# Two cross attentions on one core: row-strip scores, fewer query products, and three unread matmuls per batch

## The chip, the core and the metric

One core of a Trainium2 chip runs the whole program in one launch. The metric is the device time of a run in microseconds (us), the median of several. TensorE's two clock levels are 1.2 and 2.4 GHz; the profile gives the granted clock as a share of the upper one.

## The reference, cut to what matters

Two transformer layers over 64 sequences of 32 rows, width 128. Each layer begins with a cross attention (16 heads of 8) from the 32 rows to a context of 257 rows of width 64, then a self attention, then routed experts. The cross attention, of which there are two (x0 with biases, x1 without):

```python
qh = (q @ Wq + bq).reshape(B, LQ, 16, 8).transpose(0, 2, 1, 3)
kh = (k @ Wk + bk).reshape(B, LKV, 16, 8).transpose(0, 2, 1, 3)
vh = (v @ Wv + bv).reshape(B, LKV, 16, 8).transpose(0, 2, 1, 3)
attn = softmax(einsum('bhqd,bhkd->bhqk', qh, kh) / sqrt(8))
out = einsum('bhqk,bhkd->bhqd', attn, vh)     # then @ Wo + bo, added to x
```

## The kernel before

A tile is 128 rows of x, four batches (b = 0 to 3) of 32 rows; there are 16 tiles and so 64 batches in each cross attention. Every engine has its own queue, written out by hand in `cross_attention`, with semaphores between them; the loop `tiles` runs two tiles per turn.

For a batch, TensorE makes the scores of 16 heads in four products (`score`, L572): group j of four heads has a stationary operand `qbd`, 128 rows by 4 heads x 32 queries, in which each head's 8 rows hold its queries and all others are zero, and streams the 257 columns of the keys `KT`. Every fp32 product is two passes, each with its own weight load. VectorE takes the maxima of two groups at a time (`maximum`, L495), ScalarE the exponentials with their sums (L428), VectorE transposes the probabilities in blocks of 32x32 (`turn`, L503, two groups at a time), and TensorE multiplies them with the values (`weigh`, L591, 32 products of 32 columns on four column strips). Key 257 and the reciprocal sums go by another way: GpSimd multiplies them into `spread` (L346, L351) and TensorE adds them with two products (`spread_rows`, L602, L603). `finish` and `update` on VectorE join the parts of a tile; `output` (L608) is the product with Wo.

For the tile after, `project` (L558, L559) makes keys and values of two batches per turn from a context that GpSimd splits in a high and a low part (`split_high`, `split_low`, L198, L204); ScalarE copies them out of PSUM one by one (`key_copies`, `value_copies`), VectorE transposes the values (L464), and ScalarE and GpSimd spread them into the blocks `VB` (`spread_values`, L408, L299: three quarters of a half tile on ScalarE, one on GpSimd). GpSimd also builds `qbd` (`queries`, L307), one batch at a time, 128x512. TensorE's order for a batch n is: scores of n, spread rows of n-2, weigh of n-1, one `project` of the next tile.

Of the kernel before, what the change touches and what calls it, by code (L numbers as in the profile page):

```python
# [12 lines left out]
P = 128  # L13
D = 128
# [7 lines left out]
G, J = 4, 4  # L22
EPS = 1e-5
ACT_QUADS, POOL_QUADS = (0, 1, 2), (3,)
# [142 lines left out]
class CrossBuffers:  # L167


    def __init__(self, nc, cx):  # L170
        sb = lambda n, sh, d=F32: cx.enter_context(nc.sbuf_tensor(f"cross_{n}", sh, d))
        self.whi, self.wlo = sb("whi", [P, 3, D], F32R), sb("wlo", [P, 3, D], F32R)
        self.ctx_raw = sb("ctx_raw", [P, BT, KVP])
        self.ctx_hl = [sb(f"ctx_hl{n}", [P, BT, KVP], F32R) for n in range(2)]
        self.VB = [sb(f"vb{n}", [P, BT * 256 // 32, J, G, DH]) for n in range(2)]
        self.zero = sb("zero", [P, 1])


def cross_semaphores(nc, cx, name):
    names = ("ctx_loaded", "w_split", "ctx_split", "q_mm", "q_ready", "qbd_ready", "pair_scored",  # L180
             "max_ready", "exp_done", "p_transposed", "rsum_ready", "spread_ready", "pv_done", "rl_done", "concat_step",
             "concat_ready", "out_mm", "x_updated", "k_mm", "k_ready", "v_mm", "v_copied", "v256_ready",
             "v_turned", "v_act", "v_pool", "xb_ready")
    return {n: cx.enter_context(nc.semaphore(f"{name}_{n}")) for n in names}
# [10 lines left out]
def split_high(nc, pool, s, B, t, p):  # L195
    pool.wait_ge(s["ctx_loaded"], 32 * t + 32)
    wait(pool, s["k_mm"], 4 * (t - 1))
# [41 lines left out]
def cross_attention(nc, cx, norms, name, X, XNT, con, W, s, B):  # L239
# [7 lines left out]
    NA = len(ACT_QUADS)  # L247
    KB = 256 // 32
    with ExitStack() as mem:
# [9 lines left out]
        VS = sb("vs", [P, BT * KB, J * DH])  # L259
        v256 = [sb(f"v256{n}", [P, BT]) for n in range(2)]  # L260
        probs = [sb(f"probs{n}", [P, J, KV]) for n in range(2)]
        probsT = [sb(f"probsT{n}", [P, J, 256]) for n in range(2)]
        nmax = [sb(f"nmax{n}", [P, J]) for n in range(2)]
        sums = [sb(f"sums{n}", [P, J]) for n in range(2)]
        rsum = [sb(f"rsum{n}", [P, J]) for n in range(2)]
        spread = [sb(f"spread{n}", [P, 2, J, G, DH]) for n in range(2)]
# [3 lines left out]
        pj = [ps(f"pj{n}", [P, 512]) for n in range(2)]  # L270
        oacc = [ps(f"oacc{n}", [P, 512]) for n in range(2)]
        oacc_v, oacc_last, oacc_rsum, xo = ([o[:, k * P:(k + 1) * P] for o in oacc] for k in range(4))
        block = mem.enter_context(nc.Block())

# [9 lines left out]

        @block.sync
        def _(sp):
            load_context(sp, s, B, W, 1)
            with sp.Fori(2, T) as t:
                load_context(sp, s, B, W, t)

        @block.gpsimd
        def _(pool):
            def spread_values(t, p, h, quadrants=POOL_QUADS):

                wait(pool, s["pv_done"], 4 * (t - 1))
                for g in quadrants:
                    r = slice(32 * g, 32 * g + 32)
                    pool.wait_ge(s["v_turned"], 2 * t + h + 1)
                    nc.gpsimd.tensor_tensor(VB[p][r, 2 * h * KB:2 * (h + 1) * KB, :, g, :].rearrange("p k j d -> p (k j) d"),  # L299
                                            VS[r, 2 * h * KB:2 * (h + 1) * KB, :].rearrange("p k (j d) -> p (k j) d", j=J),  # L300
                                            zero[r, :].unsqueeze(2).broadcast_to([32, 2 * KB * J, DH]),
                                            ALU.add).then_inc(s["v_pool"], 1)

            def queries(t, p, b):
# [15 lines left out]
            for h in range(2):  # L320
                wait(pool, s["v_pool"], h)
                spread_values(0, 0, h)

            def tile(t, p, first, last):
                splits = not (isinstance(t, int) and t + 2 >= T)
                for b in range(BT):
# [3 lines left out]

                    if b == 0 and first:
                        pool.wait_ge(s["v_pool"], 2)
                    elif b == 0:
                        pool.wait_ge(s["qbd_ready"], 4 * t + 4)
                    elif b == 1 and not last:
                        pool.wait_ge(s["qbd_ready"], 4 * t + 6)
                    elif b == 1:
                        pool.wait_ge(s["v_pool"], 2 * t + 2)
                    elif b == 2 and splits:
                        pool.wait_ge(s["ctx_split"], 2 * t + 5)  # L340
                    elif b == 3 and not last:
                        pool.wait_ge(s["v_pool"], 2 * t + 3)
                    else:
                        pool.wait_ge(s["spread_ready"], 2 * n)
                    pool.wait_ge(s["exp_done"], 4 * n + 4)
                    nc.gpsimd.tensor_tensor(  # L346
                        spread[q][:, 0], con["rowmask"].rearrange("p (j g d) -> p j (g d)", j=J, g=G),
                        probs[q][:, :, KV - 1:KV].broadcast_to([P, J, G * DH]), ALU.mult).then_inc(s["spread_ready"], 1)
                    pool.wait_ge(s["rsum_ready"], n + 1)
                    pool.wait_ge(s["spread_ready"], 2 * n + 1)  # L350
                    nc.gpsimd.tensor_tensor(  # L351
                        spread[q][:, 1], con["rowmask"].rearrange("p (j g d) -> p j (g d)", j=J, g=G),
                        rsum[q][:, :].unsqueeze(2).broadcast_to([P, J, G * DH]), ALU.mult).then_inc(s["spread_ready"], 1)
                    if b == 0 and not first:
                        pool.wait_ge(s["spread_ready"], 2 * n + 2)
                        spread_values(t, p, 1)
                        if not last:
                            pool.wait_ge(s["v_pool"], 2 * t + 2)
                    if b in (0, 3) and not last:
                        c = 0 if b == 0 else 2  # L360
                        pool.wait_ge(s["spread_ready"], 2 * n + 2)
                        queries(t + 1, 1 - p, c)
                        pool.wait_ge(s["qbd_ready"], 4 * t + 5 + c)
                        queries(t + 1, 1 - p, c + 1)
                    if b in (1, 2) and splits:
                        pool.wait_ge(s["spread_ready"], 2 * n + 2)
                        if b == 1:
                            split_high(nc, pool, s, B, t + 2, p)
                        else:
                            split_low(nc, pool, s, B, t + 2, p)  # L370
                            pool.wait_ge(s["ctx_split"], 2 * t + 6)
                    if b == 2 and not last:
                        if not splits:
                            pool.wait_ge(s["spread_ready"], 2 * n + 2)
                        spread_values(t + 1, 1 - p, 0)
# [3 lines left out]
        def _(act):  # L379
            W["wait"](act)  # L380

            def key_copies(t, p, h):

                wait(act, s["pair_scored"], 8 * (t - 1))
                for c in (2 * h, 2 * h + 1):
                    act.wait_ge(s["k_mm"], 4 * t + c + 1)
                    nc.scalar.activation(KT[p][:, c, :], pj[c % 2][:, 0:KVP], ACT.Identity,
                                         bias=bias[:, 1:2] if biased else 0.0).then_inc(s["k_ready"], 1)

            def value_copies(t, p, h):  # L390

                wait(act, s["v_turned"], 2 * (t - 1) + h + 1)
                for c in (2 * h, 2 * h + 1):
                    act.wait_ge(s["v_mm"], 4 * t + c + 1)
                    nc.scalar.activation(VT[:, c, :], pj[c % 2][:, 0:256], ACT.Identity,
                                         bias=bias[:, 2:3] if biased else 0.0).then_inc(s["v_copied"], 1)
                if h == 1:
                    wait(act, s["concat_ready"], t - 1)
                    nc.scalar.activation(v256[p][:, :], pj[1][:, 300:300 + BT], ACT.Identity,
                                         bias=bias[:, 3:4] if biased else 0.0).then_inc(s["v256_ready"], 1)  # L400

            def spread_values(t, p, h, quadrants=ACT_QUADS):

                wait(act, s["pv_done"], 4 * (t - 1))
                act.wait_ge(s["v_turned"], 2 * t + h + 1)
                for g in quadrants:
                    r = slice(32 * g, 32 * g + 32)
                    nc.scalar.copy(VB[p][r, 2 * h * KB:2 * (h + 1) * KB, :, g, :].rearrange("p k j d -> p (k j) d"),  # L408
                                          VS[r, 2 * h * KB:2 * (h + 1) * KB, :].rearrange("p k (j d) -> p (k j) d", j=J)
                                   ).then_inc(s["v_act"], 1)  # L410


            nc.scalar.activation(table[:, :], con["positive"], ACT.Exp, scale=-1.0)
            for h in range(2):
                value_copies(0, 0, h)
                key_copies(0, 0, h)
# [1418 lines left out]
```

## Time and profile before

| | |
|---|---|
| median of 3 runs | 1138.14 us (1135.7 to 1138.61) |
| the profiled execution | 1137.67 us |
| its span, first to last instruction | 1135.9 us |
| mean granted clock | 0.91 |
| first cross attention, first scores to last update | 32.85 to 297.5 us |
| second cross attention | 626.51 to 889.3 us |
| busy share of the span | TensorE 81%, VectorE 69%, GpSimd 58%, ScalarE 56% |

The two cross attentions are 527 us of the 1136, so a share over the whole span says little of them. "Busy" of TensorE is time with a matmul in flight; matmuls overlap. In rows of the trace PE is TensorE's matmuls, PEld its weight loads, DVE VectorE, ACT ScalarE, POOL GpSimd; L572 is line 572 of the kernel.

### The profile page before, as it was taken

The numbers are of one execution on the slowest core, as the hardware profiler recorded it, in microseconds if no ns is written. First come the engines' busy times: TensorE is split into PE (matmuls) and PEld (weight loads), VectorE is DVE, ScalarE is ACT, GpSimd is POOL, SyncE is SP. The second block draws the span as 40 slices with busy tenths as digits, with TensorE's granted clock in tenths as the row PEclk, the third lists the DMA queues.
The fourth block names the chain that finished last, engine by engine and source line by source line (L and its number), as shares of the span: only waits on it lengthen the run. The fifth ranks groups of instructions, "written<-read, shape, count | busy, mean of one in ns | idle before, by whom it ended". The sixth has DMA issues, their size and how long they took to land. (4 is left out here: it accounts for less than half of the span.)

```text
span 1135.9 us, 39968 instructions
## 1 busy us (share of the span) xinstructions
PE 919.1 (81%) x14428; PEld 791.6 (70%) x14429; DVE 787.8 (69%) x1782; ACT 638.2 (56%) x2010; POOL 653.8 (58%) x717
## 2 busy tenths in 40 slices
PE   2799999999689999796993899998999445549983
PEld 1678877788578889654992788787877334439872
DVE  6678788878677777653647688887888664566544
ACT  2788988888534444342422788888888321214330
POOL 4888888888222222134752888888887132027772
PEclk9899999999899999976996899999999776559996
DMA  7111111110400000010125110111110000101124
GB/s 225 35 26 39 37 31 25 37 37 2 168 2 1 0 0 0 1 38 14 49 77 220 44 37 24 37 37 30 26 37 3 2 1 1 37 17 49 51 47 134
DMA packets 24521, 47.67 MB, mean 42 GB/s; under 512 B 4800, under 2 KB 16576, under 8 KB 23808
## 3 DMA queue, kind: packets, MB, share of 16 engines
q1 hardware_dynamic: 20480, 38.56, 11.3%
q0 software_dynamic: 3968, 8.13, 2.6%
q8 instruction: 46, 0.75, 0.3%
q14 instruction: 27, 0.22, 0.1%
HBM read 39.47 MB, written 7.21 MB: 41 GB/s over the span
## 5 line engine op out<-in xcount | busy, mean ns | idle before, releaser
L428 ACT ACTIVATE x_probs<-x_sc,x_nmax 128x257 f32<-128x257 f32 x512 | 236.0, 474 | 66.8 <-DVE x_nmax L495 64.3
L572 PE MATMUL x_sc<-x_kt,x_qbd 128*128 128x257 f32 x1024 | 252.5, 390 | 4.3 <-ACT x_probs L428 2.8
L503 DVE STREAM_TRANSPOSE x_probsT<-x_probs 128x512 f32<-128x512 f32 x256 | 179.5, 701 | 82.5 <-ACT x_probs L428 79.3
L572 PEld LDWEIGHTS x_sc<-x_kt,x_qbd 128*128 128x128 f32 x1024 | 179.2, 191 | 39.0 <-ACT x_probs L428 13.4
L495 DVE TENSOR_REDUCE x_nmax<-x_sc 128x2 f32<-128x514 f32 x256 | 164.8, 673 | 22.9 <-PE x_sc L572 22.2
L307 POOL TENSOR_TENSOR x_qbd<-x_qt,consts 128x512 f32<-128x512 f32 x128 | 136.1, 1063 | 41.5 <-DVE x_qt L449 11.1
L408 ACT COPY cross_vb<-x_vs 32x512 f32<-32x512 f32 x192 | 117.4, 611 | 3.2
L591 PE MATMUL x_oacc<-x_probsT,cross_vb 128*32 128x32 f32 x8192 | 98.0, 199 | 11.2 <-DVE x_probsT L503 10.5
L428 ACT ACTIVATION_READ_ACCUMULATOR x_probs<-x_sc,x_nmax 128x1 f32 x512 | 103.9, 203 | 0.0
L1226 POOL DMA_INDIRECT f_rows<-inbox,source x62 | 63.8, 1030 | 69.4 <-POOLq L962 48.5
L558 PE MATMUL x_pj<-cross_ctx_hl,cross_whi 128*128 128x258 f32 x256 | 81.6, 340 | 25.9 <-POOL cross_ctx_hl L204 23.9
L1271 PE MATMUL f_u<-f_xT,f_wt 128*128 128x128 f32 x744 | 101.6, 289 | 0.2
L591 PEld LDWEIGHTS x_oacc<-x_probsT,cross_vb 128*32 128x32 f32 x8192 | 84.1, 110 | 21.2 <-DVE x_probsT L503 13.3
L1271 PEld LDWEIGHTS f_u<-f_xT,f_wt 128*128 128x128 f32 x744 | 93.1, 201 | 3.5 <-issue 1.9
L885 ACT ACTIVATE a_q<-a_pj,a_bqk 128x128 f32<-128x128 f32 x128 | 36.4, 367 | 83.5 <-PE a_pj L708 83.4
L204 POOL TENSOR_TENSOR cross_ctx_hl<-cross_ctx_raw,cross_ctx_hl 64x1032 fp32r<-64x1032 f32 x32 | 76.1, 2379 | 4.6 <-POOL x_spread L351 4.0
L1231 POOL DMA_INDIRECT f_outbox<-f_rows,target x62 | 62.5, 1009 | 19.3 <-issue 16.8
L558 PEld LDWEIGHTS x_pj<-cross_ctx_hl,cross_whi 128*128 128x128 f32 x256 | 48.6, 190 | 34.4 <-issue 16.8
L346 POOL TENSOR_TENSOR x_spread<-consts,x_probs 128x128 f32<-128x128 f32 x128 | 52.0, 406 | 34.5 <-ACT x_probs L428 16.9
L299 POOL TENSOR_TENSOR cross_vb<-x_vs,cross_zero 32x512 f32<-32x512 f32 x64 | 66.4, 1037 | 9.1 <-POOL x_spread L351 3.0
L708 PEld LDWEIGHTS a_pj<-xnt,a_wqk 128*128 128x128 f32 x512 | 60.8, 191 | 15.2 <-issue 12.1
L708 PE MATMUL a_pj<-xnt,a_wqk 128*128 (+1 forms) x512 | 68.3, 282 | 2.3 <-PEq L73 1.2
(227 smaller groups left out, 1847.8 us busy)
## 6 DMA issues: line engine op xcount, KB each, us to landing
cross_ctx_raw<-in_ctx SPq DMA_DIRECT2D x64, 258.0 KB, 3.8
w<-in_f_w SPq DMA_DIRECT2D x1, 3456.0 KB, 12.9
w<-in_f_w SPq DMA_DIRECT2D x1, 3072.0 KB, 10.6
inbox<-rows SPq DMA_DIRECT2D x2, 1024.0 KB, 4.5
rows<-f_outbox SPq DMA_DIRECT2D x8, 256.0 KB, 4.1
w<-in_f_w SPq DMA_DIRECT2D x1, 1728.0 KB, 18.6
w<-in_f_w SPq DMA_DIRECT2D x1, 1536.0 KB, 13.9
x<-in_x SPq DMA_DIRECT2D x2, 512.0 KB, 4.6
```

What stands on the lines that cost most here:

```text
L204: nc.gpsimd.tensor_tensor(B.ctx_hl[p][CW:P, :, :], B.ctx_raw[CW:P, :, :], B.ctx_hl[p][CW:P, :, :].bitcast(F32), ALU.subtract).then_inc(s[" ...
L299: nc.gpsimd.tensor_tensor(VB[p][r, 2 * h * KB:2 * (h + 1) * KB, :, g, :].rearrange("p k j d -> p (k j) d"), VS[r, 2 * h * KB:2 * (h + 1) * ...
L307: nc.gpsimd.tensor_tensor(qbd[p][:, b, :, :], QT[:, ds(P * t + S * b, S)].unsqueeze(1).broadcast_to([P, J * G, S]), con["qmask"].unsqueeze ...
L408: nc.scalar.copy(VB[p][r, 2 * h * KB:2 * (h + 1) * KB, :, g, :].rearrange("p k j d -> p (k j) d"), VS[r, 2 * h * KB:2 * (h + 1) * KB, :].r ...
L428: nc.scalar.activation(probs[q][:, j, :], sc[j // 2][:, j % 2, 0:KV], ACT.Exp, bias=nmax[q][:, j:j + 1], accum_out=sums[q][:, j:j + 1]).th ...
L495: nc.vector.tensor_reduce(nmax[q][:, 2 * h:2 * h + 2], sc[h][:, :, 0:KV], AX.X, ALU.max, negate=True).then_inc(s["max_ready"], 1)
L503: nc.vector.transpose(probsT[q][:, 2 * h:2 * h + 2, :], probs[q][:, 2 * h:2 * h + 2, 0:256]).then_inc(s["p_transposed"], 1)
L558: nc.tensor.matmul(pj[c % 2][:, 0:KVP], whi[:, what, :], ctx_hl[p][:, c, :], start=True, stop=False)
L572: last = nc.tensor.matmul(sc[j // 2][:, j % 2, 0:KV], qbd[p][:, b, G * j:G * (j + 1), :], KT[p][:, b, 0:KV], start=True, stop=True)
L591: last = nc.tensor.matmul(oacc_v[p][32 * j:32 * j + 32, cols], VB[p][:, KB * b + kb, j, :, :], probsT[q][:, j, 32 * kb:32 * kb + 32], star ...
L708: last = nc.tensor.matmul(pj[m % 2][:, c * P:(c + 1) * P], wqk[:, m % 2, w * P:(w + 1) * P], xt, start=True, stop=True)
L1271: last = nc.tensor.matmul(u[p][:, c * P:(c + 1) * P], wt[p][:, 0, j, c * P:(c + 1) * P], xT[p][:, :], start=True, stop=True)
```

## The change

- Scores: `qbd` keeps 4 heads x 32 queries per batch, the same columns for each quarter of 32 rows, and one multiply makes it for a whole tile. A product takes one quarter (32 rows of `qbd` and of `KT`), groups 0 and 1 in a first pair, 2 and 3 in a second; each writes a bank of its own.
- The roles of the two head indices in `VB`, `spread`, `wo` and the value weights are exchanged to fit. ScalarE spreads two quarters of a half tile and GpSimd two.
- TensorE's order for batch n: first pair of n, (in b = 0 the output of tile t-2), weigh and spread rows of n-2, second pair of n, `project`, and three full 128x128 products into a part of PSUM that nobody reads before it is overwritten.
- VectorE turns all four groups at once, after the first maximum of the next batch; `finish` and `update` come later in a tile. ScalarE copies two batches of keys or values at once; `pj` is one tensor of two banks.
- GpSimd's first queries wait for the first quarter of `QT` alone; some of its waits on itself are gone.

```diff
-        qbd = [sb(f"qbd{n}", [P, BT, J * G, S]) for n in range(2)]
+        qbd = [sb(f"qbd{n}", [P, BT, J, S]) for n in range(2)]
...
-            def queries(t, p, b):
+            def queries(t, p):
                 wait(pool, s["pair_scored"], 8 * (t - 1))
                 nc.gpsimd.tensor_tensor(
-                    qbd[p][:, b, :, :],
-                    QT[:, ds(P * t + S * b, S)].unsqueeze(1).broadcast_to([P, J * G, S]),
-                    con["qmask"].unsqueeze(2).broadcast_to([P, J * G, S]), ALU.mult).then_inc(s["qbd_ready"], 1)
-            pool.wait_ge(s["q_ready"], 4)
-            for b in range(BT):
-                wait(pool, s["qbd_ready"], b)
-                queries(0, 0, b)
-            pool.wait_ge(s["qbd_ready"], 4)
+                    qbd[p][:, :, :, :],
+                    QT[:, ds(P * t, P)].rearrange("p (b q) -> p b q", b=BT).unsqueeze(2).broadcast_to([P, BT, J, S]),
+                    con["qmask"].unsqueeze(1).unsqueeze(3).broadcast_to([P, BT, J, S]),
+                    ALU.mult).then_inc(s["qbd_ready"], 1)
+            pool.wait_ge(s["q_ready"], 1)
+            queries(0, 0)
+            pool.wait_ge(s["qbd_ready"], 1)
...
+                    if b == 0 and not last:
+                        queries(t + 1, 1 - p)
+                    if b == 0 and splits:
+                        split_high(nc, pool, s, B, t + 2, p)
+                    if b == 1 and splits:
+                        pool.wait_ge(s["spread_ready"], 2 * n + 2)
+                        split_low(nc, pool, s, B, t + 2, p)
+                        pool.wait_ge(s["ctx_split"], 2 * t + 6)
+                    if b >= 2 and not last:
+                        pool.wait_ge(s["spread_ready"], 2 * n + 2)
+                        spread_values(t + 1, 1 - p, b - 2)
...
             def tile(t, p, first, last):                      # VectorE
...
                     maximum(n, b % 2, 0)
+                    if not begins:
+                        inverse(n - 1, 1 - b % 2)
+                        turn(n - 1, 1 - b % 2)
                     maximum(n, b % 2, 1)
-                    turn(n, b % 2, 0)
...
+            def score(t, p, b, h):
...
+                wait(pe, s["exp_done"], 4 * (n - 1) + 2 * h + 2)
+                for g in (2 * h, 2 * h + 1):
+                    last = nc.tensor.matmul(sc[h][:, g % 2, 0:KV], qbd[p][quarter[g], b, :, :], KT[p][quarter[g], b, 0:KV],
                                             start=True, stop=True)
...
+            def keep_active(bank):
+                for _ in range(3):
+                    nc.tensor.matmul(xo[bank], wq[:, :], con["ident"], start=True, stop=True)
...
             def tile(t, p, first, last):                      # TensorE
                 for b in range(BT):
-                    score(t, p, b)
+                    score(t, p, b, 0)
+                    if b == 0 and not early(t, 2):
+                        output(t - 2, p)
                     if b >= 2:
-                        spread_rows(t, p, b - 2)
+                        weigh(t, p, b - 2)
                     elif not first:
-                        spread_rows(t - 1, 1 - p, b + 2)
-                    if b == 2 and not first:
-                        output(t - 1, 1 - p)
-                    if b > 0:
-                        weigh(t, p, b - 1)
-                    elif not first:
-                        weigh(t - 1, 1 - p, 3)
+                        weigh(t - 1, 1 - p, b + 2)
+                    score(t, p, b, 1)
                     if not last:
                         project(t + 1, 1 - p, b // 2, 1 - b % 2)
+                    keep_active(p if b >= 2 else 1 - p)
```

## Rows read from the trace of the kernel before

**Rows 1.** Busy time of each engine over ten tiles; columns as headed.

```profile
core 0: us, PE busy (x) PEld busy (x) DVE busy (x) ACT busy (x) POOL busy (x), PEclk, DMA share, GB/s
87.18:250.67 163.49, 152.15 (x3296) 129.88 (x3283) 131.51 (x276) 144.98 (x480) 137.74 (x160) 1.00 0.13 33
```

**Rows 2.** Waits of those ten tiles: total us, times, longest.

```profile
PE x_pj L558 <- POOL cross_ctx_hl L204: 4.4, 6, 1.0
...
POOL x_qbd L307 <- POOL x_qbd L307: 3.5, 19, 0.2
```

**Rows 3.** GpSimd's groups there: form and count | busy us, mean ns | idle before.

```profile
L307 POOL TENSOR_TENSOR x_qbd<-x_qt,consts 128x512 f32<-128x512 f32 x40 | 41.9, 1048 | 8.3 <-POOL x_qbd L307 3.5 <-POOL cross_vb L299 2.5 <-POOL x_spread L351 1.7
L204 POOL TENSOR_TENSOR cross_ctx_hl<-cross_ctx_raw,cross_ctx_hl 64x1032 fp32r<-64x1032 f32 x10 | 23.8, 2382 | 1.6 <-POOL x_spread L351 1.6
L299 POOL TENSOR_TENSOR cross_vb<-x_vs,cross_zero 32x512 f32<-32x512 f32 x20 | 20.7, 1037 | 3.2 <-POOL x_spread L351 2.0 <-POOL cross_ctx_hl L204 0.8
L198 POOL TENSOR_TENSOR cross_ctx_hl<-cross_ctx_raw,cross_zero 128x1032 fp32r<-128x1032 f32 x10 | 19.1, 1906 | 2.6 <-POOL x_spread L351 2.6
L346 POOL TENSOR_TENSOR x_spread<-consts,x_probs 128x128 f32<-128x128 f32 x40 | 16.2, 406 | 6.8 <-POOL x_qbd L307 3.2 <-POOL cross_ctx_hl L198 1.5 <-POOL cross_vb L299 1.3
L351 POOL TENSOR_TENSOR x_spread<-consts,x_rsum 128x128 f32<-128x128 f32 x40 | 16.0, 399 | 3.1
```

**Rows 4.** Three groups of ScalarE and VectorE in the same ten tiles.

```profile
L408 ACT COPY cross_vb<-x_vs 32x512 f32<-32x512 f32 x60 | 36.7, 611 | 1.0
...
L503 DVE STREAM_TRANSPOSE x_probsT<-x_probs 128x512 f32<-128x512 f32 x82 | 57.5, 701 | 28.9 <-ACT x_probs L428 28.0 <-PE x_oacc L591 0.4
L495 DVE TENSOR_REDUCE x_nmax<-x_sc 128x2 f32<-128x514 f32 x82 | 52.1, 671 | 2.1 <-PE x_sc L572 1.9
```

**Rows 5.** Weight loads of one batch, by time: start us, us, engine, line.

```profile
153.88 0.30 PEld L603 LDWEIGHTS x_oacc<-consts,x_spread 128*128 128x128 f32 x2
154.24 0.67 PEld L591 LDWEIGHTS x_oacc<-x_probsT,cross_vb 128*32 128x32 f32 x64
154.96 0.19 PEld L558 LDWEIGHTS x_pj<-cross_ctx_hl,cross_whi 128*128 128x128 f32 x1
```

**Rows 6.** Matmuls of three batches of that stage, by time.

```profile
155.43 0.28 PE L559 MATMUL x_pj<-cross_ctx_hl,cross_wlo 128*128 128x258 f32 x1
...
160.27 0.17 PE L562 MATMUL x_pj<-cross_ctx_hl,cross_whi 128*128 128x4 f32 x1
...
160.41 0.46 PE L572 MATMUL x_sc<-x_kt,x_qbd 128*128 128x257 f32 x1
...
171.76 1.91 PE L572 MATMUL x_sc<-x_kt,x_qbd 128*128 128x257 f32 x8
```

**Rows 7.** Matmuls around a product on 32 rows in the self attention.

```profile
336.85 0.61 PE L708 MATMUL a_pj<-xnt,a_wqk 128*128 x4
...
337.39 1.14 PE L740 MATMUL a_z<-a_pT,a_rows 32*128 32x512 f32 x8
...
338.46 2.05 PE L708 MATMUL a_pj<-xnt,a_wqk 128*128 x16
```

**Rows 8.** Scores of batches 0, 1 and 63 of the first stage.

```profile
32.85 1.90 PE L572 MATMUL x_sc<-x_kt,x_qbd 128*128 128x257 f32 x8
40.55 0.58 PE L558 MATMUL x_pj<-cross_ctx_hl,cross_whi 128*128 128x258 f32 x1 [5.80 <-POOL cross_ctx_hl L204]
...
41.57 2.99 PE L572 MATMUL x_sc<-x_kt,x_qbd 128*128 128x257 f32 x8
...
288.60 1.98 PE L572 MATMUL x_sc<-x_kt,x_qbd 128*128 128x257 f32 x8 [0.62 <-ACT x_probs L428]
```

**Rows 9.** Scores of batches 0, 1 and 63 of the second stage.

```profile
626.51 1.90 PE L572 MATMUL x_sc<-x_kt,x_qbd 128*128 128x257 f32 x8
...
633.62 3.63 PE L572 MATMUL x_sc<-x_kt,x_qbd 128*128 128x257 f32 x8
...
880.31 1.98 PE L572 MATMUL x_sc<-x_kt,x_qbd 128*128 128x257 f32 x8 [0.62 <-ACT x_probs L428]
```

**Rows 10.** Busy time of each engine behind the first stage's idle stretch, columns as in group 1.

```profile
36.96:43.79 6.83, 3.24 (x10) 2.78 (x11) 1.75 (x4) 3.04 (x11) 6.33 (x6) 0.50 0.26 68
```

More of the change, by code:

```diff
@@ L22 @@
 G, J = 4, 4
+KB = 256 // 32
 EPS = 1e-5
-ACT_QUADS, POOL_QUADS = (0, 1, 2), (3,)
 def wait(eng, sem, value):
@@ L269, in cross_attention @@
         sc = [ps(f"sc{n}", [P, 2, 512]) for n in range(2)]
-        pj = [ps(f"pj{n}", [P, 512]) for n in range(2)]
+        pj = ps("pj", [P, 2, 512])
         oacc = [ps(f"oacc{n}", [P, 512]) for n in range(2)]
@@ L273, in cross_attention @@
         block = mem.enter_context(nc.Block())
+        quarter = [slice(32 * k, 32 * k + 32) for k in range(4)]
+        q_banks = [sc[0][:, 0, :], sc[0][:, 1, :], sc[1][:, 0, :], sc[1][:, 1, :]]
         def tiles(eng, tile):
@@ L283, in tiles, with block_of @@
             tile(T - 1, 1, False, True)
+        early = lambda t, n: isinstance(t, int) and t < n
+        def block_of(p, m, j):
+            r, c = quarter[j], slice(2 * m * KB, 2 * (m + 1) * KB)
+            return (VB[p][r, c, :, j, :].rearrange("p k g d -> p (k g) d"),
+                    VS[r, c, :].rearrange("p k (g d) -> p (k g) d", g=G))
         @block.sync
@@ L319, in _ @@
             pool.wait_ge(s["ctx_split"], 4)
-            for h in range(2):
-                wait(pool, s["v_pool"], h)
-                spread_values(0, 0, h)
+            for m in range(2):
+                spread_values(0, 0, m)
             def tile(t, p, first, last):
@@ L329, in tile @@
                     wait(pool, s["rl_done"], n - 1)
[L331 to L344, printed above, removed]
@@ L372, in tile @@
[L372 to L375, printed above, removed]
+                        spread[q][:, 1], con["rowmask"].rearrange("p (g c) -> p g c", g=G),
+                        rsum[q][:, :].unsqueeze(2).broadcast_to([P, G, J * DH]), ALU.mult).then_inc(s["spread_ready"], 1)
+                    if b == 0 and not last:
+                        if first:
+                            pool.wait_ge(s["q_ready"], 4)
+                        queries(t + 1, 1 - p)
@@ L380, in _, with key_copies @@
             W["wait"](act)
-            def key_copies(t, p, h):
+            def key_copies(t, p, m):
                 wait(act, s["pair_scored"], 8 * (t - 1))
[L385 to L397, printed above, removed]
+                act.wait_ge(s["k_mm"], 2 * t + m + 1)
+                nc.scalar.activation(KT[p][:, 2 * m:2 * m + 2, :], pj[:, :, 0:KVP], ACT.Identity,
+                                     bias=bias[:, 1:2] if biased else 0.0).then_inc(s["k_ready"], 1)
@@ L420, in tile @@
+            nc.scalar.activation(table[:, :], con["positive"], ACT.Exp, scale=-1.0)
+            for m in range(2):
+                value_copies(0, 0, m)
+                key_copies(0, 0, m)
+            for m in range(2):
+                for j in range(2):
+                    spread_values(0, 0, m, j)
             def tile(t, p, first, last):
@@ L541, in _ @@
             W["wait"](pe)
-            for c in range(4):
-                nc.tensor.matmul([sc[0][:, 0, :], sc[0][:, 1, :], sc[1][:, 0, :], sc[1][:, 1, :]][c],
-                                 wq[:, :], XNT[:, 512 * c:512 * (c + 1)], start=True, stop=True).then_inc(s["q_mm"], 1)
-            pe.wait_ge(s["w_split"], 2)
-            def project(t, p, h, what):
-                pe.wait_ge(s["ctx_split"], 2 * t + 2)
-                for c in (2 * h, 2 * h + 1):
-                    if what == 0:
-                        pe.wait_ge(s["v_copied"], 4 * t + c + 1)
-                        if c == 3:
-                            pe.wait_ge(s["v256_ready"], t + 1)
-                    else:
-                        wait(pe, s["k_ready"], 4 * t + c - 1)
-                    nc.tensor.matmul(pj[c % 2][:, 0:KVP], whi[:, what, :], ctx_hl[p][:, c, :], start=True, stop=False)
-                    last = nc.tensor.matmul(pj[c % 2][:, 0:KVP], wlo[:, what, :], ctx_hl[p][:, c, :], start=False, stop=True)
-                    if what == 1 and c == BT - 1:
-                        lk = ctx_hl[p][:, :, KV - 1]
-                        nc.tensor.matmul(pj[1][:, 300:300 + BT], whi[:, 2, :], lk, start=True, stop=False)
-                        last = nc.tensor.matmul(pj[1][:, 300:300 + BT], wlo[:, 2, :], lk, start=False, stop=True)
-                    last.then_inc(s["v_mm"] if what else s["k_mm"], 1)
@@ L566, in score, with query @@
-            def score(t, p, b):
-                n = 4 * t + b
-                pe.wait_ge(s["qbd_ready"], n + 1)
-                pe.wait_ge(s["k_ready"], n + 1)
-                for j in range(J):
-                    wait(pe, s["exp_done"], 4 * (n - 1) + j + 1)
-                    last = nc.tensor.matmul(sc[j // 2][:, j % 2, 0:KV],
-                                            qbd[p][:, b, G * j:G * (j + 1), :], KT[p][:, b, 0:KV],
+            def query(c):
+                nc.tensor.matmul(q_banks[c], wq[:, :], XNT[:, 512 * c:512 * (c + 1)], start=True,
+                                 stop=True).then_inc(s["q_mm"], 1)
@@ new lines, in project @@
+            def project(t, p, m, what):
+                pe.wait_ge(s["ctx_split"], 2 * t + 2)
+                if what == 1:
+                    wait(pe, s["k_ready"], 2 * t + m)
+                else:
+                    pe.wait_ge(s["v_copied"], 2 * t + m + 1)
+                    if m == 1:
+                        pe.wait_ge(s["v256_ready"], t + 1)
+                for h in range(2):
+                    moving = ctx_hl[p][:, 2 * m + h, :]
+                    nc.tensor.matmul(pj[:, h, 0:KVP], whi[:, what, :], moving, start=True, stop=False)
+                    last = nc.tensor.matmul(pj[:, h, 0:KVP], wlo[:, what, :], moving, start=False, stop=True)
+                if what == 1 and m == 1:
+                    moving = ctx_hl[p][:, :, KV - 1]
+                    nc.tensor.matmul(pj[:, 1, 300:300 + BT], whi[:, 2, :], moving, start=True, stop=False)
+                    last = nc.tensor.matmul(pj[:, 1, 300:300 + BT], wlo[:, 2, :], moving, start=False, stop=True)
+                last.then_inc(s["v_mm" if what else "k_mm"], 1)
@@ L1782 @@
     }
-    rows = np.array([(J * g + j) * DH + d for j in range(J) for g in range(G) for d in range(DH)])
+    turned = np.array([(J * g + j) * DH + d for j in range(J) for g in range(G) for d in range(DH)])
     arrays = {
```

228 lines of the change are left out of this document (98 added, 130 removed).

## The prediction

> **What bounds the kernel now.** I read the page first. Its busy shares leave every engine room over the span, and the chain that ended last lies in the expert stages and says nothing about the cross attentions, so I went to those by themselves. Ten tiles of the first one (from the start of a GpSimd multiply, L346, to the same multiply forty batches later) take 163.49 us, 16.35 a tile, at a granted clock of 1.00 [rows 1]. There all engines look busy: TensorE 152.2, ScalarE 145.0, GpSimd 137.7, VectorE 131.5.
>
> Which of them sets the 16.35 is read from the waits of the same stretch [rows 2]. TensorE waits for GpSimd's split context (L204), up to 1.0 us at a time. GpSimd's long entries name its own previous instruction, at most 0.2 us each time. Its six groups add up to 137.7 us [rows 3]; the other 25.75 us, over 160 instructions, are 0.16 us each. GpSimd runs its queue without a hole: it is the bound. TensorE's 93% is time with a matmul in flight, not need: its parts below add up to 14.5 a tile.
>
> **The change part by part, in time per tile (four batches).**
>
> GpSimd. The queries were four multiplies of 128x512 a tile and become one of the same size: 3 x 1.048 = 3.14 less. The value blocks go from two to four instructions of 1.037: 2.07 more. The rest stays: eight spreads, 4 x (0.406 + 0.399) = 3.22, and the splits, 1.91 + 2.38 [rows 3]. New sum 3.22 + 1.05 + 1.91 + 2.38 + 4.15 = 12.7. The pauses: 15 instructions at 0.16 give 2.4; where an instruction follows without a long wait on its own queue the pause is 0.08 (L351 behind L346, 3.1 over 40), so 1.2 below. Some half of them still wait, I take 2.0: 14.7 a tile, between 13.9 and 15.1.
>
> ScalarE and VectorE. Two value copies of 0.611 a tile leave ScalarE [rows 4], and its projection copies halve in number at double width: 14.5 - 1.2 = 13.3 or less. VectorE's eight transposes of 0.701 become four of double width; no row has that width, it lies between 0.70 (the width is free) and 1.40 (nothing gained), and I take the 1.40: 13.15 as before. The loop between the two (transpose 1.40, second maximum 0.67, two exponentials and the reciprocal about 1.2) is 3.3 a batch, and finish and the value transpose delay it by some 1.1 once a tile: 14.3. All of this stays under what follows, so it is costed at nothing; it would count only if TensorE's queue fell to 14.3 or less.
>
> TensorE. Its parts now, from batches in which it did not wait [rows 5, 6]: project 0.59 from its first load to the place of the next product (154.96 to 155.43 + 0.12), eight score passes 1.74 ((1.91 - 0.38) / 7 = 0.2186 each), spread rows 0.47 (two loads of 0.11 ahead of 153.99, then 0.25 to the next load), weigh 0.72 (154.24 to 154.96). That is 3.52 a batch, 14.1 a tile; with the two odd products (160.27 to 160.41) and the output, 14.5.
>
> What a pair of products on 32 rows costs isn't in this stage, but in the self attention: four products on 32 rows by 512 columns, L740 [rows 7]. The previous matmul starts at 337.18 (end 337.46 less 0.28), theirs at 337.39, the next full one at 338.46. So the group takes 1.07 from its first load to the next group's first load, in which each row strip streams only its own two passes: 512 columns are 2 x 0.435 by proportion to 257 in 0.2186. The four do run side by side. The 0.20 that is left over is the first load, which isn't hidden, and the array emptying before the next kind of product; and the group's first load comes 0.21 behind the last full matmul, where two full ones are 0.11 apart ((2.05 - 0.28 - 0.11) / 15). With 257 columns a pair so takes 0.20 + 2 x 0.2186 = 0.64. Its bounds are 0.44 (nothing left over) and 1.07 (four passes one behind the other); I take the row, which has the same kind of product.
>
> The new order is pair, weigh, spread rows, pair, project, three full products. It changes the kind of product five times a batch, where the old one did twice. The spread rows now follow weigh, so their first load shows: three loads of 0.11 and then 0.25 to the next kind's load (153.99 to 154.24), 0.58. The three full products are six passes at 0.11, the last followed by 0.21: 0.76 (0 below, if TensorE would have waited there anyway). In one batch of four the output stands between the pair and weigh: two loads, a stream and the emptying, 0.43. Sum of a batch: 0.64 + 0.72 + 0.58 + 0.64 + 0.59 + 0.76 = 3.93; of a tile: 15.72 + 0.14 + 0.43 = 16.3. The scores give back 0.46 a batch, the spread rows' exposed load takes 0.11 of it, and the three products take 0.76 in a queue that no longer waits for GpSimd. So TensorE takes GpSimd's place as the bound, at GpSimd's old pace: 16.3 against 16.35.
>
> Does TensorE wait in the new order? The next scores need exponentials that end about 2 us after the second pair (maximum 0.67, exponentials 1.2); the first of them are done when TensorE, after project and the full products (1.35), gets there, and the second pair comes 3.9 later. Weigh now runs two batches behind. The output needs finish, which ends about 1.8 behind the second pair; TensorE comes at 0.59 + 0.76 + 0.64 = 1.99. I count no waits; what they would cost is a rival.
>
> The starts of the stages. GpSimd makes four query multiplies ahead of the split of tile 1, and TensorE idles 5.80 us for that split [rows 8], after which half the clock is granted for 6.83 us [rows 10]; the second stage begins alike [rows 9]. Now one multiply stands there, and it starts after the first quarter of the queries, so the split is no longer the last to come. The second scores wait for the first exponentials instead. ScalarE has four value copies ahead of those instead of six, 1.2 us less than the old 3.7; by that the second scores start about 4.1 us behind the first, where the rows have 8.72 (32.85 to 41.57) and 7.11 (626.51 to 633.62). Then come batches of 3.4 (the loop above; nothing is weighed yet), 3.9 and 4.1.
>
> The sum, from the first to the last scores of a stage: 4.1 + 3.4 + 3.9 + 4.1 for tile 0, 15.9 for tile 1 (no output yet), 13 x 16.3, and 10.7 for three batches without projection: 254.0. The rows give 288.60 - 32.85 = 255.75 and 880.31 - 626.51 = 253.80. What follows the last scores keeps its length: the one more weigh there runs under the last exponentials. So 1.75 less and 0.2 more, 1.55 less: the profiled execution took 1137.67 (span 1135.9), hence **1136 us**. That execution is 0.5 under the median of 1138.14.
>
> **The rivals.**
>
> *The pairs cost only their stream, and GpSimd stays the bound (faster, 0.20).* If loads and emptying hide behind the neighbours, a pair is 0.44, and with the spread rows' load hidden as well TensorE falls to 14.3, under GpSimd's 14.7: 1.6 x 27 tiles = 43 less, 1093; with half of it hidden 1115. For it: within one kind of product the loads do hide. Against it: L740 shows the 0.2 at its end and the 0.1 at its start. By the Trainium skill ("TensorE: Matmul & The Clock Gate", Measured speedup vs the span model) products on separate row strips take together the time of one and some 4 ns for each further one; this case's trace agrees within the group of L740, and not at its edges [rows 7].
>
> *TensorE, now without slack, waits in its order (slower, 0.17).* The place is the output behind the first pair, or the spread rows behind weigh when GpSimd is late with them. 0.1 to 0.2 a batch over 118 batches is 12 to 24 more: 1148 to 1160. It decides from 0.05 a batch. For it: finish has 0.2 us of room. Against it: everything else has over 1 us.
>
> *The clock falls (slower, 0.10).* The place is the stretch around the pairs, which use 32 rows each. In a stretch like 36.96 to 43.79 [rows 10], at half the clock, eight score passes lasted 2.99 instead of 1.90; each such stretch costs about 3 us, three of them decide, ten give 1166. For it: the array does less per pass. Against it: that stretch followed an idle one, and was itself idle for more than half; the new queue has no idle time.
>
> *The pairs don't run side by side (slower, 0.05).* Two passes more in each pair, 0.87 a batch, or half of that: 1187 to 1238. L740 speaks against it.
>
> **How the numbers follow.** The forecast has 0.48, with its own range 1122 to 1150: 0.12 a batch either way, what ten pieces read to 0.01 to 0.03 can be off by. About 0.3% (3.4 us) is what a measurement of this kernel can tell from no change. Of the 0.48, 0.20 lie on the faster side of that, 0.19 within, 0.09 slower. The first rival's 0.20 are faster; of the waits' 0.17, 0.03 within and 0.14 slower; the last two slower, 0.15. Together faster 0.40, same 0.22, slower 0.38. The range 1103 to 1160 leaves out the deepest case of the first rival and most of the last two.
>
> **What the new profile would show.** TensorE near 100% busy in the stage, GpSimd waiting for others by over 1 us a tile; 0.21 ahead of a pair and 0.64 from its load to weigh's; the idle 5.80 gone; the clock at 1.00. Wrong if weigh's load comes less than 0.55 behind the pair's, if GpSimd still has no hole, if TensorE waits at the output, or if the granted clock falls inside the stage.

## The result and the profile after

The changed kernel takes 1474.28 us (median of 4 runs, 1466.0 to 1495.48) against 1138.24 (4 runs). Without the run of 1495.48 us, which was in a slower state than the others, the ratio is 1.2934, interval 1.2876 to 1.2992. The forecast of 1136 us and its range up to 1160 are both missed by far. The profiled execution took 1466.0 us, 328 more than that of before (1137.67).

First look at the clock. These are TensorE's busy share and its granted clock in the changed kernel, in 40 equal slices of 36.6 us.

```profile
PE   3998998989997899978884999898999995454984
PEclk9555565875556999987895855765665556755997
```

TensorE is busy nearly throughout, and in most slices of the two stages (the 2nd to 13th and 23rd to 33rd) it works at half the clock or little above. The mean granted clock is 0.699, before it was 0.910. Three windows follow (the columns are those of [rows 1]): the longest stretch at half clock of the first stage, and a tile of four batches at full and at half clock.

```profile
42.57:185.50 142.93, 135.07 (x1685) 101.80 (x1687) 60.64 (x107) 62.20 (x200) 61.41 (x73) 0.50 0.08 20
...
280.42:298.90 18.48, 16.54 (x349) 12.77 (x349) 12.55 (x23) 13.04 (x44) 12.55 (x15) 0.98 0.12 29
322.08:352.26 30.18, 28.24 (x350) 21.32 (x349) 12.89 (x23) 12.75 (x42) 12.59 (x16) 0.50 0.07 18
```

Before, ten tiles took 163.49 at clock 1.00 [rows 1]. Now a tile takes 18.48 at full and 30.18 at half clock, and each holds 1.94 us in which TensorE is idle (18.48 - 16.54, 30.18 - 28.24). The waits of the first stage (60 to 440 us) name it; columns as in [rows 2]:

```profile
POOL x_spread L336 <- ACT x_probs L403: 94.0, 47, 4.0
ACT x_v L377 <- DVE x_cc L450: 71.2, 13, 6.4
PEld x_pj L524 <- ACT x_v L377: 30.7, 12, 2.7
PEld x_pj L524 <- issue: 27.2, 43, 2.7
PE x_pj L524 <- ACT x_v L377: 25.3, 13, 2.0
```

The wait for the split context, L204, that stood first in [rows 2] is gone, and GpSimd, without a hole before, now waits up to 4.0 us: it is no longer the bound. In its place, 13 times in 13 tiles, TensorE's `project` (L524) waits 2.0 us for a small copy of ScalarE (L377), and that copy for the last step of `finish` (L450). One such place at full clock, all engines by time:

```profile
294.53 0.70 PE L541 MATMUL x_sc<-x_kt,x_qbd 32*128 32x257 f32 x4
294.82 2.15 POOL L307 TENSOR_TENSOR cross_vb<-x_vs,cross_zero 32x512 f32<-32x512 f32 x2
295.32 0.65 DVE L463 TENSOR_REDUCE x_nmax<-x_sc 128x2 f32<-128x514 f32 x1
295.90 0.28 DVE L446 TENSOR_TENSOR x_cc<-x_oacc,x_v 128x128 f32<-128x128 f32 x1
...
296.53 0.29 DVE L450 TENSOR_TENSOR x_cc<-x_oacc,x_cc 128x128 f32<-128x128 f32 x1
...
296.86 0.27 ACT L377 ACTIVATE x_v<-x_pj,x_bias 128x4 f32<-128x4 f32 x1 [3.33 <-DVE x_cc L450]
...
297.18 0.39 PE L524 MATMUL x_pj<-cross_ctx_hl,cross_whi 128*128 128x258 f32 x1 [1.94 <-ACT x_v L377]
...
297.76 1.20 PE L569 MATMUL x_oacc<-consts,x_wq 128*128 128x128 f32 x6
```

Read it from the bottom: `project` of the last two contexts may overwrite the projection banks only when ScalarE has copied `v256`, the values of key 257, out of them; ScalarE may write that copy of `v256` only when `finish` of two tiles earlier in the same buffer has read it; and the change moved `finish` from batch 1 to batch 3, behind a maximum (295.32) that needs the second pair of that batch (294.53). So TensorE has to give the second pair, and then waits through maximum, `finish` and copy.

In that tile the clock falls at 298.1, 0.9 us behind the end of the wait. All eight falls that the two stages show behind their first tiles lie at such a batch; of the ten such waits that began at full clock, two (277.06 and 942.63) have no fall behind them. The return is irregular: each stretch at half lasts 10 to 133 us, and the first, which begins at the start of the stage, 143.

### The profile page after: what moved, and what is told of

Its sections match the earlier page's. It is cut to its first block and busy times, and to the rows that moved or that the text cites. A ratio compares the mean times of both kernels' runs of the same rounds, so it can differ in the third digit from the quotient of the medians.

```text
span 1464.2 us, 40474 instructions
## 1 busy us (share of the span) xinstructions
PE 1233.1 (84%) x15196; PEld 978.0 (67%) x15197; DVE 781.3 (53%) x1654; ACT 596.0 (41%) x1818; POOL 614.7 (42%) x685
## 5 line engine op out<-in xcount | busy, mean ns | idle before, releaser
L541 PE MATMUL x_sc<-x_kt,x_qbd 32*128 32x257 f32 x1024 | 273.9, 634 | 0.9 <-ACT x_probs L403 0.8
L569 PE MATMUL x_oacc<-consts,x_wq 128*128 128x128 f32 x768 | 172.9, 389 | 0.0
L524 PE MATMUL x_pj<-cross_ctx_hl,cross_whi 128*128 128x258 f32 x256 | 114.1, 452 | 61.3 <-ACT x_v L377 55.3
L569 PEld LDWEIGHTS x_oacc<-consts,x_wq 128*128 128x128 f32 x768 | 157.1, 295 | 4.3 <-issue 4.3
L524 PEld LDWEIGHTS x_pj<-cross_ctx_hl,cross_whi 128*128 128x128 f32 x256 | 69.7, 272 | 131.9 <-issue 66.8
L470 DVE STREAM_TRANSPOSE x_probsT<-x_probs 128x1024 f32<-128x1024 f32 x128 | 155.5, 1215 | 0.0
L340 POOL TENSOR_TENSOR x_spread<-consts,x_rsum 128x128 f32<-128x128 f32 x128 | 51.1, 399 | 215.8 <-DVE x_rsum L475 215.0
L307 POOL TENSOR_TENSOR cross_vb<-x_vs,cross_zero 32x512 f32<-32x512 f32 x128 | 134.3, 1049 | 15.0 <-POOL x_spread L340 7.8
L541 PEld LDWEIGHTS x_sc<-x_kt,x_qbd 32*128 32x128 f32 x1024 | 113.2, 273 | 34.4 <-issue 18.4
L525 PE MATMUL x_pj<-cross_ctx_hl,cross_wlo 128*128 128x258 f32 x256 | 95.1, 377 | 0.0
L385 ACT COPY cross_vb<-x_vs 32x512 f32<-32x512 f32 x128 | 78.2, 611 | 2.2 <-issue 0.3
L204 POOL TENSOR_TENSOR cross_ctx_hl<-cross_ctx_raw,cross_ctx_hl 64x1032 fp32r<-64x1032 f32 x32 | 75.8, 2368 | 4.6 <-POOL x_spread L340 4.0
L525 PEld LDWEIGHTS x_pj<-cross_ctx_hl,cross_wlo 128*128 128x128 f32 x256 | 74.4, 291 | 0.5 <-issue 0.5
```

Of the source, the lines that this page charges most:

```text
L307: nc.gpsimd.tensor_tensor(block, values, zero[quarter[j], :].unsqueeze(2).broadcast_to([32, 2 * KB * G, DH]), ALU.add).then_inc(s["v_pool" ...
L385: nc.scalar.copy(*block_of(p, m, j)).then_inc(s["v_act"], 1)
L470: nc.vector.transpose(probsT[q][:, :, :], probs[q][:, :, 0:256]).then_inc(s["p_transposed"], 1)
L524: nc.tensor.matmul(pj[:, h, 0:KVP], whi[:, what, :], moving, start=True, stop=False)
L525: last = nc.tensor.matmul(pj[:, h, 0:KVP], wlo[:, what, :], moving, start=False, stop=True)
L541: last = nc.tensor.matmul(sc[h][:, g % 2, 0:KV], qbd[p][quarter[g], b, :, :], KT[p][quarter[g], b, 0:KV], start=True, stop=True)
```

## The experiments

Two theories. **S**: TensorE's idle time makes the clock fall, and without it the forecast's sum holds. **Rival A**: the scores on 32 rows use the array too little to hold the clock, with or without a wait. The three unread products are a question of their own. A "batch period" is from a batch's first scores to the next's. A time without a ratio is that of one run; a ratio is to the kernel before.

**1. finish earlier.**

```diff
-                    if b == 3 and not first:
+                    if b == 2 and not first:
                         finish(t - 1, 1 - p)
```

> The changed kernel with one edit: finish of the tile before runs in batch 2 instead of batch 3, so that it ends before ScalarE's copy of v256 asks for it, and the 2.0 us wait of project for that copy should go. Theory S (the wait once a tile is what makes the clock fall): the clock stays at 1.00 through both stages and the time is the one that the queue's sum gave, 1130 to 1145 us. Rival A (the scores on 32 rows leave the array too little used, whatever the waits): the wait goes, the clock falls as before; a tile at half clock is 30.2 - 1.9 = 28.3 us and at full clock 16.3, and with some 70% of the time at half as now (26.6 us a tile in the mean: 16.3 predicted, plus 328 us more over 32 tiles) that is 24.7 a tile, so 1136 + 32 x 8.4 = about 1405 us.

1178.4 us. The wait is gone, and the clock is at half for a stretch and then at full (windows of the first stage):

```profile
43.45:121.00 77.55, 77.55 (x959) 58.85 (x960) 33.87 (x58) 36.17 (x116) 35.30 (x43) 0.50 0.09 22
125.17:313.00 187.83, 187.83 (x4081) 145.86 (x4080) 146.18 (x270) 150.50 (x481) 142.20 (x174) 1.00 0.11 29
```

From 125 us to the end of the stage, and from batch 4 on in the second, TensorE has no gap and the clock stays at 1.00; a tile takes 16.11, where the prediction's sum was 16.3. But the clock fell in tile 0, where the second scores wait for the first exponentials, and stayed at half for 78 us in which TensorE was busy throughout. So the wait accounts for most (1474 to 1178). The fall in tile 0 is left; experiment 8 finds 40 us for it.

**2. No unread products, wait kept.**

```diff
-                    keep_active(p if b >= 2 else 1 - p)
```

> The changed kernel without the three unread products of each batch; finish stays in batch 3, so the wait for v256 stays. Theory U (the unread products hold the clock up): without them the clock is at half for almost the whole of both stages; a tile is 30.2 - 4 x 1.52 = 24.1 us, so 1136 + 32 x 7.8 = about 1385 us. Theory C (they only cost their time, and the clock is at half for the same 70%): 0.7 x 24.1 + 0.3 x 15.2 = 21.4 us a tile, about 1300 us. If the wait alone decides (S), 1300 to 1385 too.

1403.13 us. The clock is 0.50 from the first batch of either stage to the last, so theory U holds and C falls; batch periods are 5.47 to 8.0 behind tile 0. One tile:

```profile
226.34:251.45 25.11, 22.98 (x324) 16.20 (x324) 12.89 (x23) 12.73 (x42) 12.60 (x15) 0.50 0.08 21
```

**3 and 4. Scores on all rows, with the wait and without.** Both without unread products and with three value blocks of four on ScalarE; they differ in `finish` alone (batch 3 in the first, batch 2 in the second).

```diff
-        qbd = [sb(f"qbd{n}", [P, BT, J, S]) for n in range(2)]
+        qbd = [sb(f"qbd{n}", [P, BT, H, S]) for n in range(2)]
...
-    ... matmul(sc[h][:, g % 2, 0:KV], qbd[p][quarter[g], b, :, :], KT[p][quarter[g], b, 0:KV],
+    ... matmul(sc[h][:, g % 2, 0:KV], qbd[p][:, b, J * g:J * g + J, :], KT[p][:, b, 0:KV],
...
-    qmask = np.zeros((P, J), f32)
-    qmask[r, r // DH % J] = 1
+    qmask = np.zeros((P, H), f32)
+    qmask[r, r // DH] = 1
```

> The changed kernel with the scores on all 128 rows as in the kernel before (qbd with 16 heads, one 128x2048 multiply a tile on GpSimd), three quarters of the value blocks on ScalarE and one on GpSimd, and without the unread products; finish stays in batch 3, so the wait of ScalarE for it can stay. At full clock TensorE's parts are 1.74 + 0.72 + 0.58 + 0.59 = 3.63 a batch, 15.1 a tile. Theory S (the wait makes the clock fall): it falls here too, tiles of 25 to 30 us where it does, and the time is 1250 to 1450 us. Rival A (scores on 32 rows do it): the clock stays at 1.00 in spite of the wait; tiles of 15.1 to 17, 1100 to 1160 us.

> As the run with full rows, with finish in batch 2: neither the wait nor scores on 32 rows. S and A both: clock 1.00; TensorE 15.1 a tile, GpSimd 3.22 + 4.19 + 4.29 + 2.07 + pauses of 1.4 = 15.2, ScalarE 14.5; 15.2 against 16.35 is 37 us less, about 1100 us. If it is over 1200, the cause is in neither.

1260.59 us with the wait; without it 1142.92, ratio 1.0046 (1.0029 to 1.0064). With the wait the clock falls here too, behind nearly every tile, so S holds for the fall and A does not. Three windows, batch 35 with the wait, batch 36, and batches 37 and 38:

```profile
206.89:213.57 6.68, 4.08 (x80) 2.98 (x80) 4.07 (x8) 3.17 (x12) 4.79 (x6) 1.00 0.30 78
213.57:219.93 6.36, 6.36 (x82) 5.52 (x83) 2.52 (x5) 3.68 (x11) 1.84 (x3) 0.56 0.01 1
219.93:228.52 8.59, 7.98 (x163) 6.66 (x162) 6.30 (x12) 7.03 (x22) 6.38 (x5) 0.93 0.00 0
```

It falls behind 24 of the 28 waits. But the clock is back after 3 to 10 us. In the changed kernel that took 10 to 143 us, and in experiment 2, which like this run has no unread products, it did not come back inside a stage. Experiment 2 differs from this run in the scores and in who makes two of a tile's eight value blocks; so the slow return goes with the scores on 32 rows, though the value blocks were not tested by themselves.

Without the wait the clock is 1.00 from batch 1 on, and the expected 1100 is missed: a tile takes 16.19, not 15.2. The waits (97.74 to 243.34, nine tiles) show TensorE behind the exponentials 18 times:

```profile
ACT x_probs L403 <- DVE x_nmax L465: 19.6, 18, 1.1
...
PE x_sc L543 <- ACT x_probs L403: 10.0, 18, 0.6
```

None of these 18 waits, of up to 0.6 us, has a fall behind it.

**5 and 6. Who makes the value blocks, with all rows.** In the first ScalarE makes five of eight in place of six (one behind each batch, in one batch two), GpSimd three; in the second GpSimd gives one to VectorE.

```diff
-                for j in (3,):
+                for j in ((3,), (2, 3))[m]:
                     block, values = block_of(p, m, j)
```

> The run with full rows and the early finish, where the clock held and a tile took 16.2 instead of 15.2, because ScalarE's two value copies behind the exponentials of a batch came ahead of the next exponentials, on which the scores wait. Here ScalarE makes five of the eight value blocks of a tile (one behind each batch, two in one) and GpSimd three. If these copies set the 16.2, ScalarE needs 13.9 and TensorE 15.1, but GpSimd gets 13.0 + 1.04 + pauses of 1.8 = 15.8: 1143 - 32 x 0.4 = about 1130 us. If the loop of scores, maximum and exponentials sets it without the copies: 1143 us again.

> As the run before it, with one of GpSimd's three blocks on VectorE instead, behind its transpose of the values in batch 3. GpSimd then needs 14.8, VectorE 12.8 + 0.6 = 13.4, ScalarE 13.9, TensorE 15.1: if engine sums bound, 15.2 a tile, about 1110 us; if VectorE's copy delays the maxima, on which the exponentials wait, 1130 us or more.

1121.07 us, ratio 0.9849 (0.9818 to 0.9880), and 1129.20, 0.9917 (0.9888 to 0.9946). In the first TensorE waits for exponentials 5.4 us in twelve tiles, before 10.0 in nine, and a tile falls from 16.19 to 15.51: the copies in front of the exponentials set the 16.2. The second is slower than the first, as its second case had it; that the copy delays the maxima is not shown.

**7. Neither the wait nor the unread products** (edits 1 and 2 together).

> The changed kernel with finish in batch 2 and without the three unread products: only the scores on 32 rows, the value blocks and the reordered queue are left. If the unread products matter only where a wait has already made the clock fall, the clock is 1.00; TensorE needs 0.64 + 0.72 + 0.58 + 0.64 + 0.59 = 3.17 a batch, 13.3 a tile, so GpSimd bounds at 14.7: 1137 - 32 x 1.6 = about 1085 us. If scores on 32 rows can't hold the clock up by themselves, it is at half from the first batches on, as in the run without unread products and with the late finish, whose batches without the wait lasted 5.47, 5.69 and 6.20: 22.8 a tile, 1136 + 32 x 6.5 = about 1345 us.

1341.95 us, the second case. A window over 59 batches of the first stage:

```profile
42.35:377.00 334.65, 334.65 (x4775) 237.73 (x4778) 188.05 (x335) 188.74 (x604) 182.80 (x221) 0.50 0.08 21
```

TensorE is busy in all of the 334.65 us and the clock is at half in all of them. A stage that begins at half clock with these products stays there. Experiment 1 differs from this run in the three unread products alone, and there the clock was back at 122.6 us.

**8. The start filled** (on experiment 1).

```diff
-                    keep_active(p if b >= 2 else 1 - p)
+                    keep_active(p if b >= 2 else 1 - p, (11, 5, 3, 3)[b] if first else 3)
```

> The run with the early finish, with 8 more unread products behind batch 0 and 2 more behind batch 1 of each stage, into TensorE's wait for the first exponentials (4.42 us from scores to scores, of which 2.63 are work). In that run the clock fell in this place in both stages and stayed at half until batch 13 of the first (12 batches in 81.7 us, where full clock takes 47.9) and until batch 67 of the second, some 40 us in all. Theory S, any wait in this queue lets the clock fall: with the wait filled it stays at 1.00, 1178 - 40 = about 1138 us. If the wait is not what does it: 1170 to 1185 us.

1138.53 us, ratio 0.9997 (0.9983 to 1.0010), as S had it. The first stage is at full clock from 36.2 us on. The second is at half for its first 9.5 us (to 633.5), and then at full to its end:

```profile
38.10:277.00 238.90, 238.76 (x5148) 185.42 (x5148) 185.70 (x338) 190.26 (x609) 184.63 (x225) 1.00 0.12 30
```

**9. How many unread products hold a clock that is up?** Experiment 8 with 0, 1 and 2 in the tiles behind tile 0, in place of the last 3.

> The run with the filled start (11, 5, 3 and 3 unread products in the four batches of tile 0), and no unread product in the 15 tiles behind it; finish in batch 2. The clock is at full when they stop. If scores on 32 rows hold a clock that is up: GpSimd bounds at 14.7 a tile, about 1090 us. If the clock falls as soon as the unread products stop and does not come back: tiles of 22.8 us as in the run without any, about 1335 us.

> As the run with none behind tile 0, with one unread product a batch there. TensorE needs 3.17 + 0.25 = 3.42 a batch, 14.3 a tile, so GpSimd still bounds at 14.7. If the clock holds: about 1090 us. If it falls: 22.8 + 1.8 = 24.6 a tile at half, about 1395 us.

> As the two before it, with two unread products a batch. TensorE needs 3.17 + 0.51 = 3.68 a batch, 15.3 a tile, and bounds. If the clock holds: 1138 - 32 x 0.8 = about 1112 us. If it falls: 26.4 a tile at half, about 1450 us; in between where it falls and rises.

With none 1183.91 us, with one 1087.83, ratio 0.9546 (0.9522 to 0.9571), with two 1116.02, ratio 0.9785 (0.9753 to 0.9817). With none, neither case came: windows of the first and of the second stage,

```profile
54.00:240.00 186.00, 184.31 (x4416) 134.06 (x4419) 171.71 (x315) 172.38 (x564) 166.20 (x203) 1.00 0.14 35
...
634.66:900.00 265.34, 265.34 (x3797) 188.01 (x3796) 148.59 (x267) 144.81 (x478) 144.95 (x175) 0.50 0.08 22
```

and TensorE's only wait for another engine in the 14 us before the fall:

```profile
631.09 0.70 PE L541 MATMUL x_sc<-x_kt,x_qbd 32*128 32x257 f32 x4 [0.33 <-ACT x_probs L403]
```

The clock held through almost the whole first stage at 13.5 us a tile, fell in the second behind a gap of 0.33 us (at 633.8), and did not rise again in that stage, although TensorE had no gap. That the 0.33 us did it is likely, not shown. The gaps in the window of the first stage, 1.69 us in all (186.00 - 184.31) and 0.12 at most each, had no such effect. The first longer one has a fall behind it too: in the last tile of the first stage TensorE waits 0.61 us, and the clock falls at 244.7.

```profile
242.34 0.70 PE L541 MATMUL x_sc<-x_kt,x_qbd 32*128 32x257 f32 x4 [0.61 <-ACT x_probs L403]
```

In another mix a gap of that length did nothing: one of 0.30 us in experiment 10 (at 713.6, three unread products a batch) has no fall behind it. With one unread product TensorE is the bound and has no gap in the window below, and the clock holds in both stages:

```profile
62.59:234.38 171.79, 171.79 (x3986) 128.65 (x3985) 149.83 (x277) 151.48 (x493) 149.71 (x181) 1.00 0.14 36
```

That is the fastest kernel here, 14.3 us a tile (171.79 / 12).

**10. The wait filled, finish late as in the change** (on experiment 8, `finish` back in batch 3).

```diff
+                    if b == 3 and not first and not last:
+                        keep_active(p, 9)
                     if not last:
                         project(t + 1, 1 - p, b // 2, 1 - b % 2)
```

> The run with the filled start, with finish back in batch 3, where the change has it, and nine more unread products (9 x 0.22 = 2.0 us) in front of project in that batch: TensorE no longer idles for v256, but it loses the same time there. Theory S (TensorE's idle time, not the late finish as such, makes the clock fall): the clock stays at 1.00; 28 tiles are 2.0 us longer, 1138 + 56 = about 1194 us, and the difference to the changed kernel's 1474 is what the half clock cost. If the wait costs the clock by another way, or the ones left over beside the products are enough: 1300 to 1450 us.

1203.09 us. ScalarE waits for `finish` as in the changed kernel, batch 3 lasts as long as there (5.94 against 5.95 at full clock), and the clock does not fall:

```profile
38.50:300.00 261.50, 261.27 (x5252) 208.42 (x5254) 180.46 (x328) 185.75 (x601) 179.84 (x217) 1.00 0.11 27
```

```profile
ACT x_v L377 <- DVE x_cc L450: 36.6, 11, 3.3
```

So the time itself that the late `finish` costs is 28 tiles (14 in each stage) x 2.07 (5.94 - 3.87) = 58 us; in all this run takes 65 us more than experiment 8. The idle array costs the rest: 1474 - 1203 = 271 us, of it some 40 from the start, if that cost there what it did between experiments 1 and 8. The nine products also give TensorE more full products; experiment 1, which adds none and has no wait, holds the clock too, so no more than the closed gap is needed.

## Why the prediction was wrong

**Right.** GpSimd is no longer the bound, and TensorE takes its place. The sum of TensorE's pieces holds; from one batch at full clock in the changed kernel:

```profile
291.80 0.92 PE L569 MATMUL x_oacc<-consts,x_wq 128*128 128x128 f32 x6
292.64 0.70 PE L541 MATMUL x_sc<-x_kt,x_qbd 32*128 32x257 f32 x4
293.27 0.76 PE L558 MATMUL x_oacc<-x_probsT,cross_vb 128*32 128x32 f32 x64
293.97 0.41 PE L562 MATMUL x_oacc<-consts,x_spread 128*128 128x32 f32 x2
294.21 0.39 PE L563 MATMUL x_oacc<-consts,x_spread 128*128 128x32 f32 x2
294.53 0.70 PE L541 MATMUL x_sc<-x_kt,x_qbd 32*128 32x257 f32 x4
```

From start to start: unread products 0.84 (predicted 0.76), pair 0.63 (0.64), weigh 0.70 (0.72), spread rows 0.56 (0.58). With the waits filled or gone (experiment 8) the whole came to 1138.53 us, where 1136 was forecast. That it came so near is in part luck: a tile took 16.11 us, where 16.3 was summed, some 5 us less over 26 tiles, and tile 0 of the second stage took 19.9, where 15.5 was summed. The pairs run side by side, at the price read from L740 [rows 7].

**Wrong: "I count no waits".** This term of the sum was put at nothing, and it measured 2.07 us a tile. The step looked at the output as the only one to wait for `finish`, and found 0.2 us of room. The waiter that decides is ScalarE's `v256` copy (L377): it has two buffers, waits for `finish` of the tile that used its buffer, and `project` waits for it in turn. It stands in `value_copies` and `project` of the code, not in a row: with `finish` in batch 1 the wait had never been seen. Three places of the code wait for `finish` (`output`, the first `weigh` of a tile, and this copy), and the step followed one. Price: 58 us by itself.

**Wrong: the clock.** The sum took every batch at full clock, and the first stage alone began with 143 us at half. The rival that named the clock, with a chance of 0.10, had three errors. Its place was the pairs; the place is behind an idle TensorE. "The new queue has no idle time" was taken from the step above. And its price, 3 us a stretch, came from a fall in the kernel before, with full-row scores, that was over after 6.83 us [rows 10]; in the changed queue a fall brought up to 143 us at half speed. The two missed steps belong together: the waits cost 58 us by themselves and, through the clock, some four times as much again (271 - 40 = 231).

**Too high, without effect on the forecast:** GpSimd's 14.7 us a tile. In experiment 9 with no unread products a tile took 13.5 at full clock, under even the lower bound of 13.9: of the 2.0 for pauses at most 0.8 is left beside the 12.7 of work.

**The starts, too short.** In the first stage the second scores came 4.42 us behind the first (predicted 4.1), but the wait ahead of them let the clock fall, which the step left out. In the second stage they came 6.31 behind, because `project` still waited for the split context there:

```profile
801.16 0.58 PE L524 MATMUL x_pj<-cross_ctx_hl,cross_whi 128*128 128x258 f32 x1 [2.64 <-POOL cross_ctx_hl L204]
```

## What to carry to other kernels

When a step is moved later, list every semaphore that waits for it, buffers' reuse too, and follow each waiter to TensorE. Price an idle TensorE by what its queue does at half clock, and how soon it came back in this very mix of products, not by the gap's length. Where TensorE is the bound, a few unread products in a gap that can't be removed are cheap; each one beyond what closes the gaps costs its time (28 us from one to two a batch here, 22.5 from two to three).

## What the runs showed of the hardware

A queue of products with the scores on 32 rows and no unread ones stayed at half clock while never idle: 334.65 us of 334.65 busy at 0.50 (experiment 7), and 265.34 of 265.34 (experiment 9), yet held 1.00 for 186 us where it began there. With all-row scores, in experiment 3, the clock was back after 3 to 10 us each time. The length of a gap alone did not decide on the fall: in experiment 9 one of 0.33 us had a fall behind it, in experiment 4 the 18 of up to 0.6 us had none. What of the 32-row products does this (rows, changes of kind of product, columns) stays open. The Trainium skill ("TensorE: Matmul & The Clock Gate", HAM oscillation — how this bites in real kernels) tells of waits between bursts of matmuls that throttle the clock anew on each turn of a loop; experiment 3 agrees, with a fall behind 24 of its 28 waits. By the Trainium skill ("TensorE: Matmul & The Clock Gate", What's actually happening) activity of the array releases the throttle; experiment 7 differs, busy throughout at half clock, and the measurement decides.

The doubled transposes of VectorE, taken at 1.40 us for want of a row of that width, took 1.21, against two of 0.70 [rows 4]:

```profile
L470 DVE STREAM_TRANSPOSE x_probsT<-x_probs 128x1024 f32<-128x1024 f32 x128 | 155.5, 1215 | 0.0
```
